# Token lists of two routed feed-forwards from bf16 one-hots, and unused slots read from many rows

### What does this kernel compute?

```python
# layer 0: 32 experts, one expert for each token
logits = x_flat @ router_w.T + router_b
routed_idx = jnp.argmax(logits, axis=-1)
def expert_mlp(w1, b1, w2, b2):            # 256 -> 64 -> 256
    h = jax.nn.relu(x_flat @ w1 + b1)
    return jax.nn.relu(h @ w2 + b2)
out_flat = y_all[routed_idx, jnp.arange(n)]
...
# layer 1: 8 experts, two for each token, weighed by the softmax of their logits
gate, up = (gu[..., :F], gu[..., F:])      # 256 -> 2 x 1024
hact = up * jax.nn.gelu(gate, approximate=False)
expert_out = jnp.einsum('etf,ehf->eth', hact, down_w)
out = jnp.einsum('eth,te->th', expert_out, combine)
```

### What does the change do?

Both lists are made from one-hots in bf16. The row one-hot holds no number any more. The tile one-hot is made into two: one scaled by the row number (1 to 128, on ScalarE), one by the number of the token's tile (0 to 15, on VectorE). One matmul with twice the columns gives both, and VectorE puts the slot's token together as 128 x tile + row. In the first feed-forward an unused slot (both 0) then gets a row number from a table that runs over all 2,048 rows, in place of 0. The tile of a rank is found by rounding, not by comparing with thresholds and summing. In the second feed-forward VectorE makes half of the row one-hots, which GpSimd all made. The rank of the first feed-forward's last pass is worked out before its expert counts, and the split of the next stage's weights stands after the tiles on VectorE, no longer before them.

```diff
+WHOLE = float(3 << 22)
+ROUND = 0.5 - 0.25 / P
...
-        OHP = sb("row_onehot", [P, TILES, P])
-        OHT = sb("tile_onehot", [P, TILES, TILES0])
+        OHP = sb("row_onehot", [P, TILES, P], BF16)
+        OHT = sb("tile_onehot", [P, TILES, TILES0], BF16)
+        VAL = sb("tile_onehot_values", [P, TILES, 2, TILES0], BF16)
+        LF = sb("list_f", [P, 2, TILES0])
+        PD = sb("pad_list", [P, TILES0])
...
-                        mm = nc.tensor.matmul(pI[:, 0:TILES0], OHP[:, t, :], OHT[:, t, :], start=(t == 0),
+                        mm = nc.tensor.matmul(pI[:, 0:2 * TILES0], OHP[:, t, :],
+                                              VAL[:, t, :, :].rearrange("p n k -> p (n k)"), start=(t == 0),
                                               stop=(t == TILES - 1))
...
+                def floor_of_tiles(part, whole, rows, shift):
+
+                    step(nc.vector.tensor_scalar(part, rows, 1.0 / P, shift, ALU.mult, ALU.add))
+                    step(nc.vector.tensor_scalar(whole, part, WHOLE, None, ALU.add))
+                    step(nc.vector.tensor_scalar(whole, whole, -WHOLE, None, ALU.add))
...
+                    dve.wait_ge(s_oht, 1 if first == 0 else 2)
+                    nc.vector.tensor_tensor(VAL[:, first:last, 1, :], OHT[:, first:last, :],
+                                            pre.tile_value[:, first:last].unsqueeze(2).to_broadcast([P, n, TILES0]),
+                                            ALU.mult).then_inc(s_vt, 1)
...
                 tiles_onehot(0, TILES - TPC)
-                own_rank(PASSES - 1)
                 tiles_onehot(TILES - TPC, TILES)
+                dve.wait_ge(s_li, 1)
+                step(nc.vector.tensor_copy(LF[:, :, :], pI[:, 0:2 * TILES0].rearrange("p (n k) -> p n k", n=2)))
+                step(nc.vector.scalar_tensor_tensor(out=PD[:, :], in0=LF[:, 0, :], scalar=0.0, in1=pre.pads[:, :],
+                                                    op0=ALU.is_equal, op1=ALU.mult))
+                step(nc.vector.scalar_tensor_tensor(out=LF[:, 0, :], in0=LF[:, 1, :], scalar=float(P), in1=LF[:, 0, :],
+                                                    op0=ALU.mult, op1=ALU.add))
+                nc.vector.tensor_tensor(ID[:, :], LF[:, 0, :], PD[:, :], ALU.add).then_inc(s_id, 1)
...
-                dve.wait_ge(s_li, 1)
-                nc.vector.tensor_copy(ID[:, :], pI[:, 0:TILES0]).then_inc(s_id, 1)
...
-                dve.wait_ge(nxt.wk_split, 1)
-                nc.vector.tensor_tensor(nxt.wk_parts[:, 1, :, :], nxt.wk, nxt.wk_parts[:, 0, :, :].bitcast(F32),
-                                        ALU.subtract).then_inc(nxt.wk_split, 1)
...
+                def row_values(n, first, last):
+                    act.wait_ge(s_oht, n + 1)
+                    nc.scalar.activation(VAL[:, first:last, 0, :], OHT[:, first:last, :], ACT.Identity,
+                                         scale=pre.row_no[:, 0:1]).then_inc(s_vp, 1)
...
-                        nc.gpsimd.tensor_scalar(OHP[:, t, :], pre.rows[:, :], LO[:, t:t + 1], pre.row_no[:, t:t + 1],
-                                                ALU.is_equal, ALU.mult).then_inc(s_ohp, 1)
+                        nc.gpsimd.tensor_scalar(OHP[:, t, :], pre.rows[:, :], LO[:, t:t + 1], None,
+                                                ALU.is_equal).then_inc(s_ohp, 1)
...
+                        dve.wait_ge(s_lo, c + 1)
+                        for t in range(c * TPC, c * TPC + TPC):
+                            nc.vector.tensor_scalar(OHP[:, 1, t, :], pre.rows[:, :], LO[:, 1, t:t + 1], None,
+                                                    ALU.is_equal).then_inc(s_ohd, 1)
...
-                mm = nc.tensor.matmul(pT[0][0][:, 0:SLOT_TILES], OHP[:, i, t, :], OHT[:, i, t, :],
+                mm = nc.tensor.matmul(pT[0][0][:, 0:2 * SLOT_TILES], OHP[:, i, t, :],
+                                      VAL[:, i, t].rearrange("p n k -> p (n k)"),
...
+    arr["pad_rows"] = (1 + (np.arange(TILES0)[None, :] * P + np.arange(P)[:, None]) % TOK).astype(np.float32)
```

More of the change, by code:

```diff
@@ L72, in sb @@
     def sb(self, name, shape, dt=F32):
-        n = int(np.prod(shape[1:]))
+        n = int(np.prod(shape[1:])) // (2 if dt is BF16 else 1)
         assert self.at + n <= self.region.shape[1], name
@@ L795, in __init__ @@
         self.iota, self.before = a.sb("iota", [P, NE0]), a.sb("before", [P, P])
-        self.thresholds, self.tile_no = a.sb("thresholds", [P, TILES]), a.sb("tile_no", [P, TILES0])
+        self.tile_no = a.sb("tile_no", [P, TILES0])
         self.rows, self.row_no = a.sb("rows", [P, P]), a.sb("row_no", [P, TILES])
+        self.tile_value, self.pads = a.sb("tile_value", [P, TILES]), a.sb("pads", [P, TILES0])
         self.xn = a.sb("xn", [P, TILES, D])
@@ L802, in __init__ @@
                       (self.iota[:, :], dram["iota32"]), (self.before[:, :], dram["before"]),
-                      (self.thresholds[:, :], dram["thresholds"]), (self.tile_no[:, :], dram["tile_no0"]),
-                      (self.rows[:, :], dram["iota128"]), (self.row_no[:, :], dram["row_no"])]
+                      (self.tile_no[:, :], dram["tile_no0"]),
+                      (self.rows[:, :], dram["iota128"]), (self.row_no[:, :], dram["row_no"]),
+                      (self.tile_value[:, :], dram["tile_value"]), (self.pads[:, :], dram["pad_rows"])]
         self.all_loaded = 16 * len(self.loads)
@@ L823, in routed_ffn0 @@
         XN = pre.xn
-        RW, RB, IOTA, TRI, TH, TN = pre.router, pre.bias, pre.iota, pre.before, pre.thresholds, pre.tile_no
+        RW, RB, IOTA, TRI, TN = pre.router, pre.bias, pre.iota, pre.before, pre.tile_no
         PB, YB = 6, 4
@@ L842, in routed_ffn0 @@
         RO = sb("own_rank", [P, TILES])
-        GH = sb("rank_past", [P, TILES, TILES - 1])
+        RH = sb("rank_high", [P, TILES])
         HI, LO = sb("rank_tile", [P, TILES]), sb("rank_row", [P, TILES])
-        NG = sb("more_than", [P, NE0, TILES - 1])
-        NT = sb("tiles_of", [P, NE0])
+        NT = sb("tiles_of", [P, 2, NE0])
         TB = sb("first_tile", [P, 6, NE0])
@@ L869, in routed_ffn0 @@
         s_lo, s_ohp, s_oht, s_li = sem("rank_rows"), sem("row_onehots"), sem("tile_onehots"), sem("list")
+        s_vp, s_vt = sem("row_values"), sem("tile_values")
         s_id, s_e, s_pos = sem("tokens_known"), sem("experts_known"), sem("slots_known")
@@ L940, in token_list @@
                     for t in range(TILES):
-                        pe.wait_ge(s_oht, 1 if t < TILES - TPC else 2)
+                        pe.wait_ge(s_vp, 1 if t < TILES - TPC else 2)
+                        pe.wait_ge(s_vt, 1 if t < TILES - TPC else 2)
                         pe.wait_ge(s_ohp, t + 1)
-                        mm = nc.tensor.matmul(pI[:, 0:TILES0], OHP[:, t, :], OHT[:, t, :], start=(t == 0),
+                        mm = nc.tensor.matmul(pI[:, 0:2 * TILES0], OHP[:, t, :],
+                                              VAL[:, t, :, :].rearrange("p n k -> p (n k)"), start=(t == 0),
                                               stop=(t == TILES - 1))
@@ L1041, in own_rank @@
                     step(nc.vector.tensor_reduce(RO[:, own(c)], SX[:, own(c), :], AX.X, ALU.add))
[L1042 to L1045, removed]
+                    floor_of_tiles(RH[:, own(c)], HI[:, own(c)], RO[:, own(c)], -ROUND)
                     nc.vector.scalar_tensor_tensor(out=LO[:, own(c)], in0=HI[:, own(c)], scalar=-float(P),
@@ L1104, in _ @@
                 counted(PASSES - 1)
[L1105 to L1110, removed]
+                own_rank(PASSES - 1)
+                floor_of_tiles(NT[:, 0, :], NT[:, 1, :], CP[:, TILES, :], ROUND)
+                step(nc.vector.tensor_copy(TB[:, 0, 1:NE0], NT[:, 1, 0:NE0 - 1]))
                 for n in range(5):
@@ L1144, in _ @@
                         first_weights(u + 1)
+                dve.wait_ge(nxt.wk_split, 1)
+                nc.vector.tensor_tensor(nxt.wk_parts[:, 1, :, :], nxt.wk, nxt.wk_parts[:, 0, :, :].bitcast(F32),
+                                        ALU.subtract).then_inc(nxt.wk_split, 1)
             @block.scalar
@@ L1163, in _ @@
                     across(c)
+                row_values(0, 0, TILES - TPC)
+                row_values(1, TILES - TPC, TILES)
                 act.wait_ge(nxt.wk_loaded, 16)
@@ L1762, in __init__ @@
         self.rows, self.row_no = a.sb("rows", [P, P]), a.sb("row_no", [P, TILES])
+        self.tile_value = a.sb("tile_value", [P, TILES])
         self.tile_no = a.sb("tile_no", [P, SLOT_TILES])
@@ L1769, in __init__ @@
                       (self.rows[:, :], dram["iota128"]), (self.row_no[:, :], dram["row_no"]),
+                      (self.tile_value[:, :], dram["tile_value"]),
                       (self.tile_no[:, :], dram["tile_no"].rearrange("a t -> (a t)").partition_broadcast(P)),
@@ L1841, in routed_ffn1 @@
             CP = carve.sb("counted", [P, TILES + 1, NE1])
-            NG = carve.sb("more_than", [P, NE1, TILES])
-            TH = carve.sb("thresholds", [P, TILES])
```

(48 more changed lines are left out.)

### What did one profiled run look like?

The page is one execution under the profiler, slowest core; times in us unless marked ns, Lnnn a source line. Parts: engine busy times, 40 slices in busy tenths (PEclk is TensorE's granted clock), DMA queues, the critical chain, the costliest instruction groups (busy, mean ns, idle before and its releaser), DMA issues. The chain is left out here.

```text
span 1787.2 us, 35858 instructions
## 1 busy us (share of the span) xinstructions
PE 1572.3 (88%) x12302; PEld 1163.8 (65%) x12303; DVE 946.7 (53%) x2563; ACT 752.6 (42%) x1668; POOL 649.2 (36%) x647
## 2 busy tenths in 40 slices
PE   6998765957999999999999998785789999999997
PEld 3665554747788888888888886454655665566554
DVE  2678746427675757575757574476612222222222
ACT  4664521436566666666666664552211111111111
POOL 3567526716433333333333331553612212221221
PEclk9999955989999999999999999797589999999999
DMA  7000051843212222222222220101772111111111
GB/s 233 27 3 2 2 190 41 175 110 100 69 53 67 56 62 58 59 59 59 59 59 59 59 60 26 27 26 71 285 280 44 22 23 21 24 22 22 21 24 12
DMA packets 102730, 119.26 MB, mean 67 GB/s; under 512 B 16386, under 2 KB 95748, under 8 KB 100580
## 3 DMA queue, kind: packets, MB, share of 16 engines
q1 hardware_dynamic: 92068, 99.18, 18.1%
q0 software_dynamic: 10560, 18.70, 6.4%
HBM read 99.99 MB, written 17.86 MB: 66 GB/s over the span
## 5 line engine op out<-in xcount | busy, mean ns | idle before, releaser
L1354 PE MATMUL L1x_pS<-L1x_ctx_t_parts,L1x_queries_to_context 128*128 128x258 f32 x1536 | 211.0, 287 | 13.2 <-DVE L1x_probs L1591 12.2
L1710 POOL TENSOR_TENSOR L1x_ctx_t_parts<-L1x_ctx_t,L1x_ctx_t_parts 128x514 fp32r<-128x514 f32 x64 | 76.6, 1197 | 375.1 <-ACT L1x_ctx_t_parts L1666 375.1
L1354 PE MATMUL L1x_pM<-L1x_qt_parts,L1x_ctx_parts 128*128 128x512 f32 x768 | 196.4, 404 | 17.5 <-DVE L1x_qt_parts L1580 16.3
L1354 PEld LDWEIGHTS L1x_pS<-L1x_ctx_t_parts,L1x_queries_to_context 128*128 128x128 f32 x1536 | 196.2, 190 | 19.4 <-DVE L1x_probs L1591 8.6
L2233 ACT ACTIVATE all_x<-L1fe_pG 128x512 f32<-128x512 f32 x78 | 46.6, 597 | 330.5 <-PE L1fe_pG L2180 330.5
L1354 PEld LDWEIGHTS L1x_pM<-L1x_qt_parts,L1x_ctx_parts 128*128 128x128 f32 x768 | 140.3, 188 | 57.8 <-DVE L1x_qt_parts L1580 17.5
L1679 ACT ACTIVATE L1x_pS<-L1x_pS,L1x_neg_max 128x257 f32<-128x257 f32 x256 | 114.8, 448 | 103.9 <-DVE L1x_neg_max L1573 96.8
L2203 PE MATMUL L1fe_pY<-L1f_w_experts,all_x 128*128 x624 | 144.9, 385 | 9.3 <-ACT all_x L2241 9.2
L2180 PE MATMUL L1fe_pG<-L1f_w_experts,all_x 128*128 x312 | 148.6, 599 | 1.2 <-DVE all_x L2270 1.2
L2180 PE MATMUL L1fe_pU<-L1f_w_experts,all_x 128*128 x312 | 146.8, 593 | 0.0
L2301 DVE COPY all_x<-L1fe_pH 128x512 f32<-128x512 f32 x39 | 27.0, 691 | 226.1 <-PE L1fe_pH L2190 226.1
(11 more groups left out here) (272 smaller groups left out, 3059.5 us busy)
## 6 DMA issues: line engine op xcount, KB each, us to landing
L1x_ctx_t<-in_ctxT SPq DMA_DIRECT2D x64, 257.0 KB, 2.7
L1x_ctx<-in_ctx SPq DMA_DIRECT2D x64, 256.0 KB, 2.7
L1f_w_experts<-in_ffn_gu SPq DMA_DIRECT2D x8, 2048.0 KB, 18.4
L1x_ctx_last_rows<-in_ctx_last SPq DMA_DIRECT2D x64, 128.0 KB, 3.1
L1f_w_experts<-in_ffn_d SPq DMA_DIRECT2D x8, 1024.0 KB, 16.1
L0f_w_experts<-in_ffn_w SPq DMA_DIRECT2D x4, 1540.0 KB, 13.1
y_slots<-L0f_y SPq DMA_DIRECT2D x24, 256.0 KB, 4.5
x_rows<-all_x SPq DMA_DIRECT2D x4, 520.0 KB
```

The source lines that it names most:

```text
L1354: mm = nc.tensor.matmul(out, lhs(x), rhs(y), start=(first and n == 0), stop=(last and n == len(PARTS) - 1))
L1710: nc.gpsimd.tensor_tensor(CTr[:, i, 1, :, 0:SK], CT[:, :, :], CTr[:, i, 0, :, 0:SK].bitcast(F32), ALU.subtract).then_inc(s_ctl, 1)
```

### What were the times without the change?

| what | value |
|---|---|
| median of 3 runs | 1788.7 us (1785.62 to 1789.26) |
| the profiled execution's own time | 1789.11 us |
| its span | 1787.2 us |
| TensorE matmul, busy | 1572.3 us (88%) |
| VectorE busy | 946.7 us (53%) |
| ScalarE busy | 752.6 us (42%) |
| GpSimd busy | 649.2 us (36%) |
| mean granted TensorE clock | 0.939 |
| first feed-forward, from its tile one-hots to its last store | about 284 to 377 us of the span |
| second feed-forward, list of tokens | about 1286 to 1301 us of the span |

### What was predicted before the run?

The prediction took the two feed-forward stages as overlapped by nothing, so savings at their ends reach the span: 1788.7 - 14 - 3.5 = 1771.2, so 1771 us, 8 times in 10 between 1764 and 1778.

### Faster or slower?

New time over old: 0.9898, so faster.

| what | before | changed |
|---|---|---|
| median | 1787.52 us (4 runs, 1785.62 to 1789.26) | 1769.21 us (4 runs, 1764.74 to 1773.71) |
| ratio of the changed kernel to before | | 0.9898, 95% interval 0.9869 to 0.9926 |
| span of the profiled execution | 1787.2 us | 1771.9 us |

The kernel became faster by 18.3 us, 1.02%. The sum of the prediction was 17.5 us.

The account below looks back on a forecast made before the run.

Parts of the forecast that it names:

- The tail of the first feed-forward: Late tiles of the first feed-forward: unused slots all read row 0; spreading the rows gives back about 9 us.
- The rival that the late gathers are slow because stores run beside them: First feed-forward's late gathers: spreading gives nothing, longer VectorE chains cost more, ending near 1793 us; slower by over 0.2%: 0.02.
- The head of the first feed-forward: First feed-forward's list: earlier one-hots and bf16's halved passes, less added products and VectorE steps, bring it 3.5 us earlier.
- The weights' split moved off the head: First feed-forward's head: without the split, the gather issue of 2.70 us (others 0.95) goes too, saving 1 to 2 us.
- Head and tail together: First feed-forward: the tail, the earlier list and the moved weight split together save about 14 us.
- The second feed-forward: Second feed-forward's list: faster weight loads, less the time VectorE gives back, save 3.5 us.
- at half of that it ends 7 us sooner: Second feed-forward's list: 64 weight loads in 13.73 us, 0.215 us each; at half that it ends 7 us sooner.
- The 2 us that VectorE was to give back ahead of the list: Second feed-forward, before the list: two more products, partly hidden, and sixteen row one-hots cost about 2 us net.

### Why was the prediction right?

The measured 1769.21 us lies 1.8 us under the predicted 1771 us. The cause of the 18.3 us gained: the lists of tokens are multiplied in bf16 (with fp32 one-hots in the otherwise changed kernel it took 1784.33 us, 0.9967 of before, in place of 0.9898, which is 12.3 us), and unused slots no longer all read one row of HBM (with row 0 put back alone it took 1779.31 us, 0.9943 of before, which is 8.0 us; the stage's tiles, from the first gather to the next stage, show it as 84.61 us against 74.24). The sum was right; two of its terms were not, and in the profiled executions the errors nearly cancel.

- The tail of the first feed-forward, said to give back about 9 us because late gathers wait on one row. Held. TensorE takes 24 pairs of tiles. From the fourth pair to the last the time fell from 58.90 to 51.33 us, and from the last pair to the next stage from 10.8 to 9.9 us: 8.5 us. I took 2.5 us for a pair; it is 2.52. The spread alone, put on the kernel before, took the kernel to 1783.02 us (0.9955) and the fourth to the last pair to 50.50 us. The cause was the one named, read more sharply: with all unused slots reading row 1 it was as slow (60.37 us), with a row of its own for each tile it was not (51.34 us). It takes the tiles in flight together to make one row slow.
- The rival that the late gathers are slow because stores run beside them. It fell: the stores stayed and the slowness went with the row (59.49 us from the fourth pair to the last with row 0 put back, 51.33 with the rows spread).
- The head of the first feed-forward, said to be 3.5 us shorter by the list. Measured 2.5 us, 50.79 to 48.31 us up to the first gather. The changed kernel with fp32 lists needed 52.1 us, so bf16 gave 3.8 us and the work added around it took 1.3 us (the granted clock from 20 to 30 us after the stage's start was 0.50 in all three). I had left the second part too small.
- The weights' split moved off the head, said to give 1 to 2 us. VectorE splits the next stage's weights in one instruction of 2.28 us. With it put back ahead of the tiles, the gather issue beside it took 2.57 us where later ones took about 0.95, and the fourth pair came 14.75 us after the first gather. The changed kernel took 13.03 us there, and three kernels with the split behind the tiles and a head at the same granted clock took 13.7 to 13.8. So the term is worth about 1 us, at the lower end. The Trainium skill, "SBUF — State Buffer", section "SBUF: two separate sides", says that VectorE and GpSimd share a port pair, and that the one that starts first holds it for its whole instruction while the other is blocked; for VectorE this goes for operations in a two-port mode, and for those with two SBUF inputs where the GpSimd operation reads SBUF. The trace agrees: the split reads two tiles in SBUF and started first, the issue reads the list of slots there, and it ended 0.8 us after the split did, in the kernel before too. The first issue took 1.80 us with the split in either place, so that one is not the split's doing.
- Head and tail together, said to give 14 us: the stage gave 13.8, 5.3 up to the fourth pair and 8.5 from there on. Of the 5.3 us, the 2.5 up to the first gather and about 1 for the split are shown; the spread alone, on the kernel before, took 0.5 us off between the first gather and the fourth pair. The rest no run separates.
- The second feed-forward, said to give 3.5 us. This step failed, by the size of one term: "at half of that it ends 7 us sooner". The list of tokens is made by 32 matmuls, and they fell from 13.9 us to 2.8, not to 7. I took 64 weight loads of 0.215 us and halved the time of each. But in fp32 each matmul stands as two of them, 0.43 us, and in bf16 as one of 0.065 us (1.04 us for 16). The number of passes and the time of one both fell. The Trainium skill, "TensorE: Matmul & The Clock Gate", section "Weight-path perf modes", says that weights that are not fp32 and have 128 columns are loaded by a faster path, measured at about 2x. The trace shows 3.3 times between one fp32 load and one bf16 load, at the 1.2 GHz level, and it is this figure that counts here. The 2 us that VectorE was to give back ahead of the list were right (1.8). The stage gave 9.0 us, 5.5 more than predicted.
- What the sum left out. In the profiled executions the stretch before the first feed-forward, whose work the change leaves as it is but for one more table to load, took 4.87 us more, and the tiles of the second feed-forward 2.3 us more. These 7.2 us bring the 22.8 us of the two changed stages down to 15.3 between the two traces (with 0.3 of the stages between); the medians differ by 18.3. The 17.5 us of my sum met 18.3 partly by luck: a gain sized too small stood against a loss that was not counted.

Where the uncounted time of the first stretch lies is seen in a wait and in the granted clock. TensorE waits for a load of the context (L_ct) and then multiplies it in eight passes of 512 columns; first in the kernel before, then in the changed one:

```profile
43.56 3.70 PE L385 MATMUL L_psR<-L_ct,L_L0x_wk 128*128 128x512 f32 x8 [1.22 <-DMA L_ct<-in_ctx_head]
```

```profile
45.57 6.25 PE L385 MATMUL L_psR<-L_ct,L_L0x_wk 128*128 128x512 f32 x8 [4.47 <-DMA L_ct<-in_ctx_head]
```

Windows from 40 to 60 us, of the kernel before and then of the changed one; the third number from the end is the clock as a share of 2.4 GHz:

```profile
core 0: us, PE busy (x) PEld busy (x) DVE busy (x) ACT busy (x) POOL busy (x), PEclk, DMA share, GB/s
40.00:50.00 10.00, 8.38 (x86) 4.11 (x85) 8.29 (x24) 6.62 (x13) 8.58 (x12) 1.00 0.20 64
50.00:60.00 10.00, 8.15 (x335) 6.38 (x333) 3.99 (x9) 7.84 (x15) 2.54 (x4) 1.00 0.19 59
```

```profile
40.00:50.00 10.00, 5.53 (x9) 2.04 (x8) 4.85 (x16) 2.92 (x6) 5.78 (x9) 0.70 0.21 68
50.00:60.00 10.00, 9.60 (x256) 6.64 (x254) 3.90 (x8) 8.73 (x17) 4.80 (x6) 0.96 0.02 4
```

In the changed kernel the load was issued 2.0 us later (at 41.19 us against 39.20) and landed 2.0 us later. TensorE idled 4.47 us and then ran part of the same eight passes at the 1.2 GHz level, which took another 2.6 us: together 4.6 of the 4.87 us. Why the load was issued later no run shows. It was so in six of the seven kernels with bf16 lists: idle 3.3 to 4.5 us, the eight passes 5.4 to 6.4 us, the granted clock from 40 to 50 us 0.69 to 0.83. In the seventh, with all unused slots on row 1, and in the three with fp32 lists the wait was 1.1 to 2.2 us, the passes took 3.70 us and the clock was 1.00.

Whether the change has any part in this is open. The first feed-forward began at 242.9 to 243.8 us in the three profiled executions with fp32 lists and at 244.6 to 248.6 us in the seven with bf16 lists. The one more table is not the reason by itself: two of the three with fp32 lists load it too, and one of these differs from the changed kernel in nothing but the number format of the lists. One profiled execution of each kernel can't tell chance from cause here. At the end of the program, the last 22 us before the final 8 show a clock of 1.00 before and 0.92 after. From the second feed-forward's tiles to the end the seven kernels with bf16 lists, which run the same instructions there, took 479.5 to 482.7 us and the other three 480.1 to 481.0, so the 2.3 us lie within the 3.2 us by which these seven differ.

### What carries over to other kernels?

Padding that all points at one row is not free: look at the gathers of the last, emptiest tiles, and let padding alternate between a few rows. A one-hot product is exact in bf16 if each value is cut into parts that bf16 holds (here row and tile number), and where the moving side is narrow the weight loads set the pace, so count passes and the time of one pass apart. Before summing the gain of a change, compare stages from their own start and not whole spans, since a stretch whose work was the same moved by up to 5.7 us between the traces here.

### What did the runs show of the hardware?

- One row of 1 KB read by all unused slots made the same 2304 packets of the gather queue take 51.1% of the 16 DMA engines' time from 290 to 372 us; spread over 2,048 rows they took 25.5% in the changed kernel and 26.9 to 29.1% in three others. The landing of a gather then took at most 3.8 us, and at most 4.0 to 5.2 in the three others, in place of 14.1. Two rows taken in turn by the tiles held it to 4.7 us. Why one row is that slow no run here shows.
- In the head of the first feed-forward the granted clock is not the same from one execution to the next. From 20 to 30 us after the stage's start it was 0.50 in four profiled executions, the changed kernel's among them, and 0.84 in the six others. There the first gather came 45.6 to 45.8 us after the start in place of the changed kernel's 48.3, on the same instructions. In the stage's first 4 us the four had 0.61 to 0.62 and the six 0.86 to 0.94, so it went with the clock at which the stage began, ahead of the changed lists. The whole stage took 122.6 us in the changed kernel and 120.4 to 121.1 us in the three of the six that read eight rows, one row for each tile or two rows in turn: by that estimate the changed kernel would have gained 1.5 to 2.1 us more in such an execution. All three kernels with fp32 lists are among the four, so whether the format has a part in it is open here too.
- Waits for gathers can go on to cost clock. With row 1 for all, TensorE idled between pairs from 340 to 350 us, and the granted clock in the window from 350 to 355 us was 0.55. With row 0 put back in the changed kernel it was 0.66 in the same window. With two rows in turn it stayed at 1.00. It is not certain to happen: the kernel before waited as much and kept 1.00.
